# Behind layer 0's expert loop: the order of gathers and roots, and the order of low-rank products and their additions

**Profile.** One profiled execution on the slowest core, in us unless ns is written; L12 is line 12 of the kernel. 1 busy time (PEld: TensorE's weight loads), 2 busy tenths in 40 slices (PEclk: granted clock), 3 DMA queues, 4 the chain that ended last, 5 costly groups with the idle time before them and its releaser, 6 DMA issues. The chain is left out here.

```text
span 1332.7 us, 24808 instructions
## 1 busy us (share of the span) xinstructions
PE 1136.7 (85%) x8776; PEld 751.1 (56%) x8776; DVE 779.5 (58%) x1757; ACT 567.7 (43%) x1673; POOL 578.5 (43%) x644
## 2 busy tenths in 40 slices
PE   5899888699999958687998799978978999988790
PEld 3566545477777723563665355435556777755350
DVE  3685634556666585595784555346855666644632
ACT  3454343144555314034552256004664677671260
POOL 3476353523333431032563244554755665550334
PEclk9999799599999978899998899989998999997895
DMA  9100132100000000210001222110000000000122
GB/s 323 62 2 14 32 67 49 30 1 2 1 2 1 1 0 2 92 43 1 2 2 33 77 68 62 54 26 1 2 2 1 2 1 2 2 2 1 51 68 71
DMA packets 36439, 41.90 MB, mean 31 GB/s; under 512 B 3448, under 2 KB 30464, under 8 KB 35504
## 3 DMA queue, kind: packets, MB, share of 16 engines
q1 hardware_dynamic: 31312, 28.84, 7.0%
q0 software_dynamic: 4864, 9.97, 3.4%
q10 hardware_dynamic: 144, 1.50, 0.3%
HBM read 30.34 MB, written 9.96 MB: 30 GB/s over the span
## 5 line engine op out<-in xcount | busy, mean ns | idle before, releaser
L315 PE MATMUL bank<-small 128*128 128x512 f32 x378 | 186.8, 649 | 9.8 <-PEq L1280 6.6
L1558 POOL DMA_INDIRECT oT_s<-token_rows,token_of x88 | 86.6, 984 | 157.2 <-POOLq L1280 89.2
L882 ACT ACTIVATE work<-bank 128x1024 f32<-128x1024 f32 x96 | 98.3, 1024 | 117.8 <-PE bank L704 117.8
L797 DVE TENSOR_REDUCE kv<-bank 128x8 f32<-128x1024 f32 x96 | 117.0, 1224 | 53.8 <-PE bank L695 53.8
L315 PEld LDWEIGHTS bank<-small 128*128 128x128 f32 x378 | 77.4, 211 | 103.2 <-issue 103.0
L2146 POOL TENSOR_TENSOR work<-work,tiny 128x512 f32<-128x512 f32 x64 | 66.1, 1041 | 127.9 <-DVE tiny L2048 127.8
L695 PE MATMUL bank<-kv,qT 32*128 32x512 f32 x384 | 105.5, 655 | 9.9 <-POOL kv L645 9.9
L2552 ACT ACTIVATE work<-bank,tiny 128x128 f32<-128x128 f32 x256 | 92.0, 429 | 13.9 <-DVE tiny L2490 13.9
L653 POOL TENSOR_TENSOR kv<-kv,small 128x512 f32<-128x512 f32 x48 | 50.1, 1044 | 90.4 <-DVE kv L805 90.4
L2618 POOL TENSOR_TENSOR kv<-arena_b 128x640 f32<-128x640 f32 x32 | 48.8, 1545 | 77.9 <-DVE arena_b L2479 77.9
L704 PE MATMUL bank<-kv 32*128 32x256 f32 x512 | 72.6, 398 | 1.0 <-ACT work L882 1.0
(11 more groups left out here) (389 smaller groups left out, 2741.6 us busy)
## 6 DMA issues: line engine op xcount, KB each, us to landing
sorted_y<-kv SPq DMA_DIRECT2D x22, 256.0 KB, 2.3
arena_a<-in_l_w_dram SPq DMA_DIRECT2D x2, 1024.0 KB, 9.8
work<-in_l_rows_dram SPq DMA_DIRECT2D x1, 2048.0 KB, 9.4
small<-in_small_dram ACTq DMA_DIRECT2D x1, 1468.0 KB, 6.4
oT_s<-token_rows,token_of POOLq DMA_INDIRECT x88, 2.8
two_T<-in_ctxT_dram SPq DMA_DIRECT2D x1, 1024.0 KB, 11.2
arena_a<-in_l_gate_dram SPq DMA_DIRECT2D x1, 1024.0 KB, 9.0
arena_a<-in_l_up_dram SPq DMA_DIRECT2D x1, 1024.0 KB, 11.6
```

Source lines behind the costliest of these rows:

```text
L315: pe.matmul(ps[bank][:], ident, wsq[:, 0:4, :].rearrange("p n d -> p (n d)"), start=True, stop=True)
L797: v.tensor_reduce(at, banks[:, 2 * h:2 * h + 2, :].rearrange("p g (j k) -> p g j k", j=4), AX_X, ALU.max, negate=True).then_inc(s_mx, 1)
L882: s.activation(prob[b % 2][:, h * 1024:(h + 1) * 1024], banks[:, 4:6, :].rearrange("p g k -> p (g k)"), ACT.Exp, scale=scale)\
L1558: g.indirect_dma_start(tile_in[:, j % GROUP, :], None, token_rows[layer], bass.IndirectOffsetOnAxis(ap=token_of[:, j:j + 1], axis=0))\
```

**Old kernel.**

| what | value |
|---|---|
| time, median of 3 runs | 1336.02 us (1335.2 to 1339.41) |
| the profiled execution's own time | 1334.47 us |
| its span in the profile | 1332.7 us |
| TensorE busy in the span | 85% |
| VectorE, GpSimd, ScalarE busy | 58%, 43%, 43% |
| mean granted TensorE clock | 0.927 of full speed |
| granted clock from 232.0 to 266.8 us | 0.50 |
| from the first gather to the first projection of layer 1 | 230.56 to 266.84 us |

**Computes.**

```python
# layer 0's experts: each token goes to one of 8 experts; the outcome is added to x through a gate
x = x + jnp.tanh(g_ffn[0]) * _L0_ffn_ref(_layernorm(x, axis=-1), ...)
# layer 1: attention over the context and x, both normalised
x = x + jnp.tanh(g_xattn[1]) * _L1_xattn_ref(ctx_1024, _layernorm(x, axis=-1), mask_BxS2_bk1, ...)
...
# layer 2's experts: three matrices per expert, each with a low-rank addition of rank R = 16
def _lora_in(xf, W, b, A, B):
    base = jnp.einsum('td,ehd->teh', xf, W)
    low = jnp.einsum('ter,ehr->teh', jnp.einsum('td,erd->ter', xf, A), B)
    return base + low + b
...
h1 = _lora_in(xf, W1, b1, A1, B1)
h3 = _lora_in(xf, W3, b3, A3, B3)
g = jax.nn.silu(h1) * h3
y_e = _lora_out(g, W2, b2, A2, B2)
```

**Modification.** For layer 0, GpSimd issues all 16 gathers first and takes the four roots after them. The low-rank products are made in pieces of 128 columns for two experts at a time, with the three matrices, whose factors lie on partitions 0 to 15, 32 to 47 and 64 to 79, next to each other in the order; six banks are used, three to a pair of experts. The copies of the transposed context use banks 0 and 1 in place of 3 and 4. VectorE makes the additions of three pairs (9) ahead of chunk 0 and those of the last pair (3) behind the statistics of chunk 0; it scales chunks 0 to 2 behind the statistics of chunk 3, where before each was scaled behind the statistics of the next.

```diff
--- before.py
+++ after.py
@@ -1524,11 +1524,13 @@
                     sem("context_normed"), sem("context_turned"), sem("context_copied"))
                 s_prod, s_lora = sem("low_rank_products"), sem("low_rank_added")
                 ctx_rows = kT[:].rearrange("p (b d) -> p b d", b=NB)
-                lora_banks, ctx_banks, x_banks = (7, 0, 1, 2), (3, 4), (5, 6)
+
+
+                lora_banks, ctx_banks, x_banks = ((0, 1, 2), (3, 4, 7)), (0, 1), (5, 6)
 
                 factors_a = [qT[32 * m:32 * m + 16, 1024:2048] for m in range(3)]
                 factors_b = [xT[32 * m:32 * m + 16, :] for m in range(3)]
-                lora_at = lambda u: arena_b[:, u // 4, u % 4 * 2:u % 4 * 2 + 2, :].rearrange("p e n -> p (e n)")
+                lora_at = lambda p, m: arena_b[:, m, 2 * p:2 * p + 2, :].rearrange("p e n -> p (e n)")
             if layer == 2:
                 s_key = sem("second_keys")
             tile_in = oT_s[:, 0:GROUP * P].rearrange("p (r d) -> p r d", r=GROUP)
@@ -1585,9 +1587,12 @@
                     for c in range(NC):
                         for k in range(choices):
                             for b in range(c * TPC, (c + 1) * TPC):
-                                if layer != 3 and k == choices - 1 and c >= 2 and b % TPC == 2:
+                                if layer == 2 and k == choices - 1 and c >= 2 and b % TPC == 2:
                                     root(c - 2)
                                 fetch_back(k, b)
+                    if layer == 0:
+                        root(0)
+                        root(1)
                     if layer != 3:
                         root(NC - 2)
                         root(NC - 1)
@@ -1655,25 +1660,23 @@
                     run_steps(pe, step)
                     if layer == 0:
                         pe.wait_ge(s_w["lora"], 16 * 6)
-                        for m in range(3):
-                            for e in range(E):
-                                u = (m * E + e) // 2
-                                if u >= 4 and e % 2 == 0:
-                                    pe.wait_ge(s_lora, u - 3)
-                                o = ps[lora_banks[u % 4]][:, e % 2 * 256:(e % 2 + 1) * 256]
-                                fb = factors_b[m][:, e * 256:(e + 1) * 256]
-                                fa = factors_a[m][:, e * P:(e + 1) * P]
-                                if m < 2:
-                                    ins = pe.matmul(o, fa, fb, start=True, stop=True)
-                                else:
-                                    for h in range(HALVES):
-                                        ins = pe.matmul(o[:, h * P:(h + 1) * P], fb[:, h * P:(h + 1) * P], fa,
-                                                        start=True, stop=True)
-                                if e % 2:
-                                    ins.then_inc(s_prod, 1)
+                        for p in range(E // 2):
+                            if p >= 2:
+                                pe.wait_ge(s_lora, 3 * (p - 1))
+                            for e in (2 * p, 2 * p + 1):
+                                for h in range(HALVES):
+                                    for m in range(3):
+                                        o = ps[lora_banks[p % 2][m]][:, e % 2 * 256 + h * P:e % 2 * 256 + (h + 1) * P]
+                                        fb = factors_b[m][:, e * 256 + h * P:e * 256 + (h + 1) * P]
+                                        fa = factors_a[m][:, e * P:(e + 1) * P]
+                                        ins = pe.matmul(o, *((fa, fb) if m < 2 else (fb, fa)), start=True, stop=True)
+                                        if e % 2 and h:
+                                            ins.then_inc(s_prod, 1)
                         for c in range(NC):
                             pe.wait_ge(s_cn, c + 1)
-                            if c >= 2:
+                            if c < 2:
+                                pe.wait_ge(s_lora, 9)
+                            else:
                                 pe.wait_ge(s_ce, c - 1)
                             transposes(pe, ctx_rows, ctx_banks[c % 2], c).then_inc(s_ct, 1)
                         pe.wait_ge(s_yc, nt)
@@ -1806,9 +1809,12 @@
                             if b % TPC == TPC - 1:
                                 ins.then_inc(s_cn, 1)
                         v.wait_ge(s_w["b"], 16 * 4)
-                        for u in range(3 * E // 2):
-                            v.wait_ge(s_prod, u + 1)
-                            v.tensor_tensor(lora_at(u), lora_at(u), ps[lora_banks[u % 4]][:], ALU.add).then_inc(s_lora, 1)
+
+                    def add_low_rank(p):
+                        for m in range(3):
+                            v.wait_ge(s_prod, 3 * p + m + 1)
+                            v.tensor_tensor(lora_at(p, m), lora_at(p, m), ps[lora_banks[p % 2][m]][:], ALU.add)\
+                                .then_inc(s_lora, 1)
 
                     def norm_chunk(c):
 
@@ -1830,6 +1836,9 @@
                                                   ALU.subtract, ALU.mult)
                         ins.then_inc(s_nx, 1)
 
+                    if layer == 0:
+                        for p in range(3):
+                            add_low_rank(p)
                     for c in range(NC):
                         for k in range(choices):
                             v.wait_ge(s_back[k][c], 16 * TPC)
@@ -1839,8 +1848,11 @@
                                                        scalar=tg["f", 0], in1=xc, op0=ALU.mult, op1=ALU.add)\
                                     .then_inc(s_done, 1)
                                 norm_chunk(c)
-                                if c:
-                                    scale_chunk(c - 1)
+                                if c == 0:
+                                    add_low_rank(3)
+                                if c == NC - 1:
+                                    for n in range(NC - 1):
+                                        scale_chunk(n)
                                 continue
                             for b in range(c * TPC, (c + 1) * TPC):
                                 ch.add(v.scalar_tensor_tensor(out=base[:, b, :], in0=back[k][:, b, :],
```

**After the run.** The edit saved 0.51% of the run time.

Over eleven runs each, the kernel takes 1330.49 us after the change (1324.85 to 1335.38) and 1336.44 us before (1334.18 to 1340.63). The ratio is 0.9949, with a 95% interval of 0.9929 to 0.9969: 5.95 us between the medians, and by the interval between 4.1 and 9.5 us. The profiled execution took 1324.85 us and has a span of 1322.8 us; it is the shortest of the eleven, so the 9.9 us between the two spans (1332.7 - 1322.8) are not the gain. The traces serve for the stretch that was changed.

A forecast was written before the change was run, and what follows sets the result against it. Gathers, held by a root waiting 5.49 us for VectorE, set the end behind layer 0's tile loop. 8.0 us earlier less 2.4 us of scaling nets 5.6 us, layer 1 near 261.2; expected 1330.4 us, between 1327.5 and 1333.5.

The forecast's parts named there:

- The gathers set the end, and chunk 3 starts 8.0 us earlier: Behind layer 0's tile loop: gathers every 1.25 us, last starting at 249.3 us; chunk 3 at 251.9 instead of 259.8.
- The scaling put off costs 2.4 us: Behind chunk 3's statistics VectorE scales four chunks where it scaled two: 2 x 1.18 = 2.4 us more on the path.
- The roots of chunks 0 to 2 fit behind the gathers: Roots, about 1 us each, fit between last gather and end of chunk 3's statistics at 254.1 us, adding nothing.
- VectorE would be through chunks 0 to 2 at about 247 us: Nine additions from 232.1 us, three more and three chunks need 15 us if products keep up; done before 251.9.
- The order of the products matters little: Old-pace products, additions until 246 us, would still let chunk 0 and the others finish about when chunk 3's rows land.
- The products, in smaller pieces, fall behind and the time grows: Rival: 128-column products with own weight loads; last additions hold chunks 1 to 3 until 262 us; about 1339 us; slower 0.04.

**Why the prediction was right in the time, and what it left out.**

The main cause is that the gathers no longer wait behind a root. In the kernel before, GpSimd's root of chunk 0 stood ahead of gather 11 and waited 5.49 us for VectorE, which was held by twelve additions; the last gather started 26.7 us behind the first, after the change 19.2 us. Two runs show it, each with one half of the change. With only the order of gathers and roots changed and the chunks scaled last, the additions as slow as before, layer 1 started 30.2 us behind the first gather; with only the products and additions changed, 30.8 us; before it was 36.3 us, with the whole change 30.3 us. The two halves remove the same wait, so they don't add up.

- **The gathers set the end, and chunk 3 starts 8.0 us earlier.** Right; it was 7.55 us. The forecast took 1.25 us for each gather; one of them, the seventh, held GpSimd for 1.39 us where the others take 0.94. It did so in all three profiles with the new order of products (1.38 to 1.39 us) and in none of the three with the old one. What holds it, the runs don't show. The Trainium skill, "PSUM — Partial Sum Buffer", section "Engine vs sequencer instructions", says that GpSimd's queue is strict FIFO; the trace of before agrees: gather 11 started at 249.93 us, behind the root that ended at 249.74.
- **The scaling put off costs 2.4 us.** The mechanism is right, the term was too large: scaling four chunks took 4.19 us and scaling two 2.36, which makes 1.83 us. From the end of the last scaling to layer 1 it was 2.24 us where it had been 2.48. The sum is 7.55 - 1.83 + 0.24 = 5.96 us up to layer 1's start, and 5.6 were forecast.
- **The roots of chunks 0 to 2 fit behind the gathers.** Right: they ended at 252.64 us, ahead of the end of chunk 3's statistics at 253.30.
- **VectorE would be through chunks 0 to 2 at about 247 us.** Too early: that is 16.4 us behind the first gather, and the forecast left out that chunk 2's own rows arrive only 16.8 us behind it. The statistics of chunk 2 were done 19.1 us behind the first gather. This cost nothing, since chunk 3's rows came later still.
- **The order of the products matters little.** Right, once the gathers are ahead and the scaling is last: with the old products layer 1 started 30.24 us behind the first gather, with the new ones 30.32 and 30.26 us in two profiles. The sentence would be wrong for the old order of the roots, where the new products alone won 5.5 us.
- **The products, in smaller pieces, fall behind and the time grows.** This rival did not come: the last addition was done 11.4 us behind the first gather, 15.4 us before. In the new order TensorE makes six products of 256 columns, in 24 records, in 1.9 us, at the half clock; two of the old ones took 1.7 us there. The Trainium skill, "TensorEngine Tiling (Array Packing)", section "Key Properties", says that different tiles of the array can load weights and multiply in parallel. The trace agrees: the records of the three matrices, whose factors lie on different partitions, start within about 0.02 us of each other and last 0.42 us.
- **What was left out: the clock at layer 1's start.** The forecast ended at that start and carried 5.6 us through to the end. In fact a second gain follows: layer 1's first 4.2 us ran at a granted clock of 1.00 where it had been 0.50, and its first mask product (a bf16 matmul 6.7 us behind layer 1's start before) came another 2.0 us earlier. By the profiles it belongs to the scaling put last. Then the sixteen transposes of x run in one piece of about 4 us, right ahead of layer 1, in place of pieces of 1.1 to 2.4 us with idle time of up to 5 us between them, and the clock rises in that stretch (a mean of 0.62 from their start to layer 1's). That the one piece raises it is argued from these rows; no run changed the piece without the order of the scaling. All three profiles with the late scaling have it, none of the three without; between one profile each of two kernels that differ in nothing else, both with the gathers ahead and the old products, it is 0.50 against 1.00. The Trainium skill, "TensorE: Matmul & The Clock Gate", section "What's actually happening", calls the throttled state the default, which activity releases. The rows of the sixteen transposes agree; but the products of rank 16 in the kernel before kept TensorE busy for 7.00 of 7.00 us, and the clock stayed at 0.50.

By the traces the change was thus worth 8.0 us by layer 1's first mask product, and the medians moved by 5.95 us in the first set of runs (1336.44 to 1330.49 us) and by 5.0 us in a second (1338.43 to 1333.42 us). Part of it is missing there. It is not lost soon in the traces: a transfer some 80 us behind layer 1's last mask product comes 299.85 us behind the first gather before, and 291.96 and 291.63 us in the two profiles of the whole change. The rise of the clock may not come in every execution: another piece of sixteen transposes, as long, some 10 to 18 us earlier, raised it in three profiles of six. And later stages vary: in the profile with the gathers ahead, the scaling last and the old products the clock fell again, to 0.88 over 14 us of layer 1, and two executions of the whole change differ by 6.5 us in two stages that were not touched. How much of the clock's 2.0 us an average execution keeps, and whether the change has any part in the later falls, stays open; no run tells it apart. Nor do the times show the distance between the kernels: the one with only the gathers put ahead of the roots reaches the first mask product 3.9 us later than the whole change does, and its median of 1332.01 us is not above the 1333.42 of the whole change in the same set. The forecast of 1330.4 us lies within 0.1 us of the median of the first set, and that is luck: a gather that took longer and a scaling that cost less nearly cancel, the 2.0 us of the clock were left out, and by their spread the times can't tell 6 from 8 us.

**What to carry to other kernels.**

In an engine that issues transfers, an instruction that waits for another engine delays every transfer behind it: put the transfers first and what waits last, and then move what depends on it last too, or that takes the wait over (with the roots alone put last, and the scaling left where it was, 1.8 us more up to layer 1). Two changes that remove one wait don't add up: do one, look at which wait ends last, and only then do the other. A stage that runs in pieces with gaps can leave the next one at the half clock, so work put off into one dense piece right ahead of a matmul stage may be worth more than its place on the path says (2.0 us here, up to layer 1's first mask product).

**What the runs showed of the hardware.**

TensorE's products of rank 16 kept the engine busy without a break from 238 to 245 us in the kernel before (7.00 of 7.00 us), and the granted clock stayed at 0.50. The clock had even fallen with the engine busy by the profile: from 229 to 230 us, from 230 to 231 and from 231 to 232.24 it was 1.00, 0.61 and 0.50, and the products filled all three stretches. Sixteen transposes of x in one piece of about 4 us brought it back in three profiles of three. The sixteen transposes of the context, of the same shape and also in one piece of 4.0 us, 10 to 18 us earlier in the kernels with the late scaling, raised it in three of the six profiles (two of them with the late scaling) and left it at 0.50 in the other three; where it rose, it was back at 0.50 when TensorE went on. So "busy" in the profile doesn't say whether the clock will rise, and in these profiles a piece of 4 us was followed by the full clock in some executions and not in others. A root of 128x4 values costs GpSimd 1.03 us, a little more than a gather of 128 x 128 float32 values (64 KB) costs it to issue (0.94 us).
